# First steps of the second half woven into the last cross-attention tile, and the flag read near the end

## The edit

Five things are altered. (1) The buffers of the second half are allocated at the top (three of them share space with `wk_abs`), and its per-engine programs become named parts that the first stage calls: projections, scores, values and output of tiles 0 and 1, and the projections of tile 2, stand inside the last cross-attention tiles and between the weight turns. The second half proper begins at step 1 or 2. (2) The weights are rounded in 12 slices of 24 blocks instead of 13 of 22, the layer norm statistics are split into 13 and 3 tiles instead of 15 and 1, and the weight turns go through three banks instead of five. (3) All engines read the flag once, in step 18's place, with a branch hint placed ahead; where it is set, stage two and the whole second half are done again with counters offset by 16. Only the last down product and the last store follow the branch. (4) TensorE waits at the start for the identity alone, not for all masks, and runs 9 and 5 products of the identity with itself around the first turn. (5) It runs 11 and 4 such products around the last hidden turn; their results are not used.

```diff
-        NS = T - 1 - W0
+        NS = T - 2 - W0
-        N_PARTS = ((0, T - 1), (T - 1, T), (0, T))
+        N_PARTS = ((0, T - 3), (T - 3, T), (0, T))
-        wt_bank = (bank[2], bank[3], bank45[:, 0, :], bank45[:, 1, :], bank67[:, 1, :])
+        wt_bank = (bank45[:, 0, :], bank45[:, 1, :], bank67[:, 0, :])
+        def turn_over(n, out):
+            for _ in range(n):
+                nc.tensor.matmul(out, ident[:], ident[:], start=True, stop=True)
...
 (TensorE, first stage)
-                    pe.wait_ge(s_const_ready, 1)
+                    pe.wait_ge(s_ident, 1)
+                    turn_over(9, bank[2][:, 0:P])
                     turn(0)
+                    turn_over(5, bank[2][:, 0:P])
...
                     project_k(T - 1)
+                    pe.wait_ge(s_sh, T - 1)
+                    rest.turn_xn(0)
                     project_q(T - 1)
                     weigh(T - 2, T - 1)
+                    rest.wait_xnT(0)
                     scores(T - 1)
+                    pe.wait_ge(s_load, 16 * 5)
+                    pe.wait_ge(s_oc, T - 1)
+                    rest.project_qk(0, None)
                     project_v(T - 1, T - 1)
+                    rest.project_v(0, None)
+                    pe.wait_ge(s_sh, T)
+                    rest.scores(0, 0)
                     output(T - 2)
+                    rest.turn_xn(1, 1)
                     weigh(T - 1, None)
+                    rest.values(0)
+                    pe.wait_ge(s_oc, T)
+                    rest.project_qk(1, None)
...
                     output(T - 1)
+                    rest.turn_o(0)
+                    rest.project_v(1, None)
+                    rest.scores(1)
...
+                    rest.output(0)
                     pe.wait_ge(s_wq, NS)
...
+                    pe.wait_ge(s_topsread, 1)
+                    pe.wait_ge(s_x1, T + 1)
+                    turn_weights(0, 6)
+                    rest.turn_xn(2)
+                    rest.values(1)
+                    rest.project_qk(2, 2)
+                    turn_weights(6, len(groups))
+                    rest.project_v(2, None)
+                    rest.turn_o(1)
...
 (VectorE, tiles 14 and 15; the slice of tile 14 is gone)
+                    step.begin(T - 2)
+                    softmax_shift(T - 2)
+                    watch_queries(T - 2)
+                    dve.wait_ge(s_n_st, T - 3)
+                    statistics(0, n_step)
+                    watch_context(T - 3)
+                    softmax_divide(T - 2)
+                    add_residual(T - 3)
+                    turn_probs()
+                    shifts(dve, 0)
+                    take_stats(T - 3)
+                    spread_k(T - 1)
...
+                    rest.take_max(0, 0)
+                    rest.subtract_max(0)
                     watch_context(T - 1)
+                    rest.turn_exp(0)
+                    add_residual(T - 2)
                     take_stats(T - 2)
+                    rest.divide(0)
...
 (all engines; here TensorE)
-                for _, _, pe_program, _, _ in stages:
-                    pe_program(pe)
+                rest = rest_pe(pe, 0)
+                cross_pe(pe, rest)
+                rest.steps(2)
+                with failed(pe):
+                    keys_pe(pe)
+                    again = rest_pe(pe, T)
+                    again.recount()
+                    again.steps(-1)
+                    again.settle()
+                rest.last()
...
+                    if last_gate:
+                        turn_over(11, bank[1][:, 0:P])
...
+                def last():
+                    pe.wait_ge(s_f_hq, T)
+                    turn_hidden(s_l_ht)
+                    turn_over(4, bank[1][:, 0:P])
+                    pe.wait_ge(s_l_hc, 1)
+                    pe.wait_ge(s_f_out, T)
+                    multiply_down(s_l_d)
```

More of the change, by code:

```diff
@@ L131, in perceiver_layer @@
         w_amax, w_scale, w_inv = sb("w_amax", [P, WB]), sb("w_scale", [P, WB]), sb("w_inv", [P, WB])
+        n_xn = sb("n_xn", [P, D])
+        n_xnT = sb("n_xnT", [P, KD, P])
+        a_qT = sb("a_qT", [P, KD, P])
+        a_kb = sb("a_kblocks", [P, KD, BT, RH, SQ])
+        a_s = sb("a_s", [P, H, SQ])
+        a_sT = sb("a_sT", [P, H, SQ])
+        a_m = sb("a_m", [P, H])
+        a_inv = sb("a_inv", [P, H])
+        a_o = sb("a_o", [P, D])
+        a_oT = sb("a_oT", [P, KD, P])
+        a_res = sb("a_res", [P, D])
+        f_stats, f_mv, f_ve, f_rstd = sb("f_stats", [P, 6]), sb("f_mv", [P, 2]), sb("f_ve", [P, 1]), \
+            sb("f_rstd", [P, 1])
+        f_xn = sb("f_xn", [P, D])
+        f_grid_x = sb("f_grid_x", [P, D])
+        f_amax_x, f_scale_x, f_inv_x = sb("f_amax_x", [P, NB]), sb("f_scale_x", [P, NB]), sb("f_inv_x", [P, NB])
+        f_grid = sb("f_grid", [P, F])
+        f_amax, f_scale, f_inv = sb("f_amax", [P, FB]), sb("f_scale", [P, FB]), sb("f_inv", [P, FB])
+        f_xq = sb("f_xq", [P, D])
+        f_xqT = sb("f_xqT", [P, KD, P])
+        f_work = sb("f_work", [P, 3, F])
+        f_th, f_h, f_hn = (f_work[:, i, :] for i in range(3))
+        f_hq = sb("f_hq", [P, F])
+        f_out = sb("f_out", [P, D])
         s_dw, s_wq = sem("weight_steps"), sem("weight_slice_quantised")
@@ L162, in perceiver_layer, with mark, failed @@
                                    wdT[0:rows, cs[0]:cs[-1] + 1, :].rearrange("p c d -> p (c d)")))
+        ahead = {}
+        def mark(eng):
+            ahead[eng.engine] = eng.mark_branch_hint_location()
+        @contextmanager
+        def failed(eng):
+            eng.wait_ge(s_known, 1)
+            flag = eng.value_load(needs_all_keys[0:1, 0:1], min_val=0, max_val=1)
+            name = f"all_keys_{eng.engine.value}"
+            branch = eng.br_cond(flag, f"{name}_begin", f"{name}_end")
+            branch.branch_hint(ahead[eng.engine])
+            with nc.body(f"{name}_begin", valid_engines=bass.OrderedEngineSet([eng.engine])):
+                yield
+                eng.br(f"{name}_end")
+            nc.switch_bb(f"{name}_end")
         def statistics(part, step):
@@ L380, in pool_program, with pe_program @@
                             blanks()
+                    step.end()
                     roots(pool, 0)
-                    step.end()
+                    pool.wait_ge(s_load, 16 * 5)
+                    rest.residual(0)
                     roots(pool, 1)
-                def pe_program(pe):
+                def pe_program(pe, rest):
                     def turn(t):
@@ L506, in pe_program, with act_program @@
                     output(T - 1)
-                    pe.wait_ge(s_wq, NS)
[L509 to L523, removed]
+                    rest.turn_o(0)
+                    rest.project_v(1, None)
+                    rest.scores(1)
+                    pe.wait_ge(s_tops, 1)
+                    for i in range(2):
+                        last = nc.tensor.transpose(bank45[0:1, 1, i * P:(i + 1) * P], tops[:, i:i + 1], ident[:])
+                    last.then_inc(s_topsall, 1)
+                    rest.output(0)
+                    pe.wait_ge(s_wq, NS)
+                    pe.wait_ge(s_topsread, 1)
[7 more added lines that the diff above has]
+                    rest.turn_o(1)
+                def act_program(act, rest):
                     def turned(src):
@@ L590, in act_program, with copy_weights @@
                             copy_xc(t + 2)
+                    def copy_weights(n0, n1):
+                        for n in range(n0, n1):
+                            parts, rows, width, dst = groups[n]
+                            act.wait_ge(s_wt, n + 1)
+                            nc.scalar.copy(dst, wt_bank[n % len(wt_bank)][0:rows, 0:width]).then_inc(s_wtc, 1)
                     spread_k(T - 1)
+                    rest.normalise_n(0)
+                    rest.copy_xn(0)
                     copy_q(T - 1)
@@ L594, in act_program, with dve_program @@
                     exp(T - 1)
+                    rest.copy_qk(0)
                     copy_v(T - 1)
-                    copy_o(T - 1)
[L597 to L602, removed]
+                    act.wait_ge(s_clear, 3)
+                    rest.copy_v(0)
+                    rest.normalise_n(1)
+                    rest.exp(0)
+                    rest.copy_xn(1)
+                    copy_o(T - 1)
+                    rest.copy_qk(1)
+                    rest.copy_oT(0)
+                    rest.copy_v(1)
+                    rest.normalise_n(2)
+                    copy_weights(0, 3)
+                    rest.exp(1)
+                    copy_weights(3, 6)
+                    rest.copy_xn(2)
+                    rest.grid_x(0)
+                    rest.copy_qk(2)
+                    copy_weights(6, len(groups))
+                    rest.copy_v(2)
+                    rest.copy_oT(1)
+                def dve_program(dve, rest):
                     def tile_of(buf, t):
@@ L786, in dve_program @@
                     dve.sem_inc(s_known, 1)
-                    shifts(dve, 0)
```

(152 more changed lines are left out.)

1162 lines of the change are left out of this document (557 added, 605 removed).

## The computation

```python
x = x + cross_attention(layernorm(x), ctx)     # 16 heads of 64, query i sees keys 0..i
x = x + self_attention(layernorm(x))           # 16 heads of 16, causal, bias bo
x = x + fp4_linear(silu(fp4_linear(h, w_gate)) * fp4_linear(h, w_up), w_down)   # h = layernorm(x), 256 -> 704 -> 256
# fp4_linear rounds both operands to the FP4 grid in blocks of 16, then multiplies
```

## Baseline

| | before |
|---|---|
| time, median of 3 (lowest to highest) | 565.67 us (564.17 to 567.05) |
| profiled execution: time, span | 565.48 us, 563.8 us |
| PE busy | 527.3 us (94%) |
| PEld busy | 426.0 us (76%) |
| DVE busy | 450.7 us (80%) |
| ACT busy | 207.5 us (37%) |
| POOL busy | 46.1 us (8%) |
| mean granted PE clock | 0.982 |

### One profiled run, no edit

How to read it: one execution, slowest core, us unless ns; L and a number is a source line. 1 busy time by engine, 2 the same in 40 slices (tenths; PEclk the granted TensorE clock), 3 DMA queues, 4 the chain that set the end, 5 groups by cost and what they waited for, 6 DMA issues and landing times.

```text
span 563.8 us, 19390 instructions
## 1 busy us (share of the span) xinstructions
PE 527.3 (94%) x8190; PEld 426.0 (76%) x8190; DVE 450.7 (80%) x873; ACT 207.5 (37%) x410; POOL 46.1 (8%) x84
## 2 busy tenths in 40 slices
PE   3999999999999999999895889999999999999875
PEld 3788888889888889888774766777777777777653
DVE  4747999898889898889770559988888888898883
ACT  1332333323233323233333335454445555544221
POOL 6101000000000000000020011111111111111100
PEclk9999999999999999999997879999999999999998
DMA  7963322132221022221200000000000000000000
GB/s 257 383 178 95 92 86 71 22 93 86 75 75 54 22 75 75 75 75 37 96 22 3 2 2 2 11 9 9 9 9 9 9 9 9 9 9 10 10 9 20
DMA packets 25773, 31.08 MB, mean 55 GB/s; under 512 B 14608, under 2 KB 22672, under 8 KB 23696
## 3 DMA queue, kind: packets, MB, share of 16 engines
q1 hardware_dynamic: 25744, 30.68, 16.8%
HBM read 28.57 MB, written 2.10 MB: 54 GB/s over the span
## 4 chain that ended last, share of the span: by engine, by line
PE 49%; issue 29%; DVE 14%; ACT 4%; POOL 3%; POOLq 0%; DVEq 0%; ACTq 0%
PE bank L413 10%; PE bank L435 10%; PE bank L404 10%; PE bank L460 9%; PE bank L451 4%; ACT x_oT L549 3%; DVE f_xn L1464 2%; POOL f_rstd L1147 2%; DVE f_h L1473 1%; PE bank L1268 1%; DVE f_amax_x L1559 1%; DVE f_xn L1598 1%; PE bank L1244 1%; PE bank L1220 1%; DVE f_h L1482 1%
## 5 line engine op out<-in xcount | busy, mean ns | idle before, releaser
L413 PEld LDWEIGHTS bank<-x_xcT,xwk 128*128 128x128 f32 x512 | 61.6, 198 | 3.1 <-DMA xwk<-in_L_xattn_w_k_dram 1.1
L413 PE MATMUL bank<-x_xcT,xwk 128*128 128x128 f32 x512 | 62.1, 281 | 1.5 <-ACT x_xcT L530 1.5
L404 PE MATMUL bank<-x_xcT,xwq 128*128 128x128 f32 x512 | 59.9, 275 | 0.3 <-DVE xall L662 0.3
L435 PE MATMUL bank<-xwv,x_xcT 128*128 128x512 f32 x128 | 59.2, 605 | 1.0
L404 PEld LDWEIGHTS bank<-x_xcT,xwq 128*128 128x128 f32 x512 | 58.5, 192 | 0.5 <-DVE xall L662 0.5
L460 PE MATMUL bank<-xwo,x_oT 128*128 128x256 f32 x256 | 58.0, 379 | 0.3 <-ACT x_oT L549 0.3
L460 PEld LDWEIGHTS bank<-xwo,x_oT 128*128 128x128 f32 x256 | 47.5, 190 | 6.6 <-issue 0.9
L1220 PE MATMUL bank<-wdT,f_hqT 128*128 128x256 f32 x192 | 47.3, 398 | 4.7 <-DVEq L1489 2.7
L565 ACT COPY x_k_blocks<-bank 64x512 f32<-64x512 f32 x32 | 18.6, 581 | 86.5 <-PE bank L413 86.3
L1220 PEld LDWEIGHTS bank<-wdT,f_hqT 128*128 128x128 f32 x192 | 36.3, 196 | 10.5 <-ACT f_hqT L1331 5.5
L435 PEld LDWEIGHTS bank<-xwv,x_xcT 128*128 128x128 f32 x128 | 23.0, 189 | 28.1 <-issue 24.7
(11 more groups left out here) (156 smaller groups left out, 934.6 us busy)
## 6 DMA issues: line engine op xcount, KB each, us to landing
x_ctx_slab<-in_ctx_dram SPq DMA_DIRECT2D x16, 1028.0 KB, 4.9
out_dram<-f_out SPq DMA_DIRECT2D x16, 128.0 KB, 1.7
xall<-in_x_dram SPq DMA_DIRECT2D x1, 1280.0 KB, 14.1
x_first_keys<-in_ctx_dram SPq DMA_DIRECT2D x16, 80.0 KB, 5.3
xwk<-in_L_xattn_w_k_dram SPq DMA_DIRECT2D x1, 1024.0 KB, 5.7
xwq<-in_L_xattn_w_q_dram SPq DMA_DIRECT2D x1, 1024.0 KB, 7.8
xwv<-in_L_xattn_w_v_dram SPq DMA_DIRECT2D x1, 1024.0 KB, 10.2
xwo<-in_L_xattn_w_o_dram SPq DMA_DIRECT2D x1, 1024.0 KB, 12.6
```

Source lines behind the costliest of these rows:

```text
L404: last = nc.tensor.matmul(bank67[:, j // 4, (j % 4) * P:(j % 4 + 1) * P], xwq[:, k, j * P:(j + 1) * P], xcT[:, k, :], start=(k == 0), stop ...
L413: last = nc.tensor.matmul(bank[2 + j // 4][:, (j % 4) * P:(j % 4 + 1) * P], xwk[:, k, j * P:(j + 1) * P], xcT[:, KD + k, :], start=(k == 0 ...
L435: last = nc.tensor.matmul(bank45[:, half, :], xcT[:, KD + k, :], xwv[:, k, half * 512:(half + 1) * 512], start=(k == 0), stop=(k == KD - 1))
```

## A guess before measuring

TensorE was taken to bound the kernel nearly everywhere; gains of 13 + 1.5 (passage and following stretch), 3 (beginning) and 2 us (end) sum to 19.5 us, so 546.0 us, between 540.0 and 552.5.

## On the chip

New time over old: 0.9739, so faster.

| | before | after |
|---|---|---|
| time, median (lowest to highest) | 564.92 us (563.44 to 567.05) | 550.14 us (548.88 to 552.17) |
| ratio to before, 95% interval | | 0.9739 [0.9689, 0.9789] |
| profiled execution: time, span | 565.48 us, 563.8 us | 551.36 us, 549.6 us |
| mean granted PE clock of that execution | 0.982 | 0.990 |

What follows compares the result with a forecast made beforehand.

Steps and rivals of the forecast that it cites:

- the likeliest case: Whole kernel: a gain of 19.5 us, to 546.0 us; faster by over 0.5% was given a chance of 0.93.
- Where the time was sought: TensorE idles or runs at a lower clock in three places: beginning, passage to the second half, last tile; 19.5 us together.
- The passage: Into the second half: weaving removes idle time and lower clock, 13 us, plus 1.5 us from full clock in the following stretch.
- 4 us of idle time: In the passage: idle time left after weaving, from the first turn's wait and from three banks instead of five, 4 us.
- VectorE's shift: In the passage: the first turn waits for its shift behind VectorE's tile 14, part of the 4 us kept idle.
- The beginning: First key projection: earlier turns on a warm engine give 2.2 + 0.7, about 3 us.
- The end: Last down product: 12 products take 4.54 us and need 2.8; filler products give about 2 us.
- The branch near the end: At the last tile: the branch now placed there falls into the wait for VectorE; no cost was counted.
- The worst case: Longer straight code stalls in issue, 5.39 us on each of four engines, 21.6 us: 568 us; slower had chance 0.03.

## Review

### Why the prediction was right, and where its terms were not

The prediction was 546.0 us (540.0 to 552.5), faster with a chance of 0.93. The kernel took 550.14 us instead of 564.92: right in direction and inside the range, but its gain was 4 us short of the likeliest case. Forecast were 14.5 us in the passage into the second half (from the last key projection of stage one to the first gate product), 3 at the beginning and 2 at the end; the pair of traces shows gains of 13.1 and 2.7 us and a loss of 1.6.

The cause of the gain, in three parts that were run apart. With the old branch written out and given a hint, and nothing else, the kernel gained 5.3 us. With only the earlier start of TensorE and the filler products at the start and around the last turn it gained 6.4 us. Both together, nothing woven, took 554.38 us; the whole change took 549.84 us beside it. So 10.5 of the 15 us come without weaving a single step, and the weaving, with the smaller weight slices and the later branch that belong to it, adds 4.5 us. Without any hint it adds about as much, 4.2 us: 553.27 us woven against 557.50 us with the two ends alone.

*Where the time was sought.* The prediction held that the change acts at the beginning, in the passage and on the last tile, since only they leave TensorE idle or slow. For the loop of the second half the traces bear this out: the two keep a constant distance of 15.8 us there (first gate product at 332.00 and 316.19 us, a hidden turn at 508.98 and 493.21 us). The steps right behind the loop were missed: TensorE waited there in the kernel before already, 1.04 and 1.62 us.

*The passage: 13 + 1.5 us forecast, 13.1 us in the traces.* The same 873 products took 62.0 us before and 48.9 us after; 7.1 us of the difference are idle time and 6.0 us slow clock. The size was near; two readings inside it were not. First, the prediction credited the weaving with all of it. Of the hole of 5.39 us behind the branch 3.1 us were a cost of the branch: with the hint 2.26 us were left, which end with ScalarE's work. The passage then took 55.4 us, and 4.0 of the 6.6 us won came from its clock, a mean of 0.94 instead of 0.86. Weaving removed what a hint can't, the waits of tiles that depend on themselves: 10.3 us idle without it, 6.1 us with it, at equal clock. Second, the prediction kept 4 us of idle time; they are 6.1 us. It put the first wait down to VectorE's shift. The shift stood at 266.4 us; ScalarE took it up only after spreading the keys (1.17 us) and needed 0.60 us to normalise, so TensorE idled 1.98 us and then ran the last query projection at a mean clock of 0.69 (5.32 us instead of 3.7). With the two lines of ScalarE exchanged both were gone, and the kernel took 547.85 us instead of 549.30; the rest of the expected 3.5 us was lost to a stall of 1.97 us in issue with slow clock behind it. The other reason for the 4 us, three banks instead of five, shows as one wait for ScalarE's copies, 1.1 us.

The Trainium skill, "Runtime: NRT & Kernel Launch", section "Instruction fetch mechanics", says that a taken branch out of the current window makes the engine fetch the target before it can go on. The hole of 5.39 us before and the 2.09 us behind the unhinted branch at the end agree with it: they end 1.7 and 1.5 us after a 16 KB transfer of kind "instruction" has landed on queue q8, and with the hint on the old branch no transfer starts on q8 in the 11 us ahead of the first turn. The same section holds fetching in straight code to be mostly hidden; TensorE's stalls of 0.5 to 2.7 us in issue inside the straight code of the passage, in every trace, do not agree. They too end 1.3 to 1.6 us after such a transfer has landed. That q8 feeds TensorE is inferred from these times alone.

*The beginning: 3 us forecast, 3.6 us won, 2.7 us kept.* The first key projection, with filler products ahead of it, took 3.84 instead of 5.94 us, as forecast, and started at 8.07 instead of 9.59 us, when its weights landed. The granted clock shows no reason: the windows view has 1.00 for both stretches (9.59:15.50 before, 8.07:11.90 after), but the traces hold no record of the clock until 14.05 us before and 6.62 us after, and about then the products become faster. Whether the fillers or the earlier start did it was not run apart. At 52 us TensorE then stalls for 1.88 us in issue. The stall is there (1.3 to 1.9 us) in all traces of kernels with the new beginning, and in none of the three kernels with the old one. It ends 1.2 to 1.5 us after an instruction transfer on q8 that lands at 50.3 to 51.2 us; with the old beginning one lands at 49.1 to 49.3 us, and TensorE comes to this place only at 53.8 us or later. Put back, the old beginning cost about 4 us.

*The end: 2 us forecast; the step that failed.* The last down product went from 4.54 to 2.86 us, and without the fillers the kernel lost 2.4 us, so that term was right. But from the first gate product to the end the traced pair lost 1.6 us: two earlier down products, behind waits of 1.34 and 2.03 us for VectorE, ran at a mean clock of 0.62 (4.5 instead of 2.8 us each, 3.4 us in all), where the kernel before had waited 1.04 and 1.62 us and kept full clock. The prediction took the clock as a matter of the places where it was low before. It moves: other executions of the changed kernel had one of the two slow or, by their mean clock (0.997), neither. With fillers in front of them both ran at full clock in all three traces of kernels that had them, for no gain in the median (549.51 against 549.30 us). So the slow products at the end are only part of the shortfall: the six executions of one group that by their clock had neither still took 548.2 to 549.7 us.

*The branch near the end.* The prediction held that it costs nothing, since it falls into a wait for VectorE. That is so only with its hint. Without it TensorE stood 2.09 us in issue at the last hidden turn, and the kernel took 553.27 us, 3.8 us more by ratio; 1.7 us of that are the later turn, the rest goes with a lower clock (0.991 in all six executions), for a reason not shown.

*The worst case*, that the longer straight code stalls in issue on four engines in turn for 21.6 us, was not seen: the trace has three stalls of 0.8 to 1.9 us, all TensorE's, and none over 0.3 us on VectorE, ScalarE and GpSimd.

### What to carry to other kernels

Before weaving code across a branch, try the branch with a hint in its place: here that alone was worth 5.3 us, and an earlier start with filler products at both ends 6.4 us, against 4.5 us for the weaving. Price a hole by the slow products behind it as well, and look for the lower clock behind the waits that the new schedule leaves; here it turned up, among others, behind waits of 1.2 to 2.7 us. Where an engine stalls in issue, ask the DMA view for instruction transfers just ahead of the stall's end. Where an engine's program is a fixed order, look for the wait in that order before blaming the data: one exchanged pair of lines removed the longest wait left in the passage (1.98 us).

### What the runs showed of the hardware that was not expected

- The granted clock falls behind waits in some executions and not in others of the same kernel: the down product of tile 13 took 4.52 us behind a wait of 2.03 us in three traces (one of them without the hint) and 2.83 us behind the same wait in a fourth. In one group the same kernel took 548.0 us at a mean clock of 0.997 and 553.0 us at 0.991.
- TensorE stalls in issue at fixed places, 1.4 to 2.7 us in the middle of the last scores whether woven or not, 1.3 to 1.9 us at 52 us, in the first pass of a loop, when it gets there early. In the 14 traces there are 45 such stalls of 0.2 us and more, those behind the branch included, and each ends 1.2 to 1.7 us after a 16 KB transfer of kind "instruction" has landed on queue q8. What sets the time of these transfers is open.
- Filler products near the end kept the clock up: with 11 + 4 products whose results nobody reads the last down product took 2.86 us, without them 5.25 us at a mean clock of 0.54, and the kernel 2.4 us more.
